# A state-space tile's decay exponents and turned rows made around the preceding tile's product, and tile 0 ahead of the last convolution gates

## The chip, the cores and the metric

The kernel runs on one core of one Trainium2 chip. The metric is the device time of one execution in microseconds (us), taken as the median of several runs. Five engines work side by side on their own queues, each in order, and meet at semaphores: TensorE (PE in the profile, with its weight loads as PEld), VectorE (DVE), ScalarE (ACT), GpSimd (POOL) and SyncE (SP), which issues the transfers.

## The reference, cut to what matters

Four layers of cross attention follow one another on a batch of 4 sequences of 512 rows of 256. Ahead of the first attention stands a state-space block (8 heads of 64, state 128), and this is the part that the change touches:

```python
z, xBC, dt = split(rms(x, norm_w) @ in_proj_w)
dt = softplus(dt + dt_bias)
xBC = silu(conv_b + sum(padded[:, k:k + L, :] * conv_w[:, k] for k in range(4)))
xh, Bm, Cm = split(xBC)                      # 8 heads x 64, 128, 128
h = h * exp(dt * A) + (dt * xh) (x) Bm        # scanned over the rows
y = h @ Cm + D_skip * xh
out = x + rms(y * silu(z), gnorm_w) @ out_proj_w
```

## The kernel before, in words

Each engine's order is written out by hand in one function per engine. The program has three stages. **Stage A** (0 to about 181 us) makes the keys and values of all four layers for 16 tiles of 128 context rows, and between them the convolved inputs `xc` of the state-space block: 24 items of 128 channels by 512 rows, each with a copy (`keep_item`), three multiply-adds on DVE (L1098, `conv`) and a gate on ACT (L714, `silu`). **Stage B** (to about 341 us) is the state-space block in 16 tiles k of 128 rows, k = 4c + b for part c of sequence b. **Stage C** is the attention, begun by the first scores (L1860) as soon as four queries are made.

A tile of stage B does the following on PE: the decay exponents of eight heads (L1648 and L1654, bf16, into two PSUM banks); five transposes and one product of the convolved rows (L1660, L1661, L1662: rows x, B and B times C); the transposes of the preceding tile's gated result (L1484, `turn_last_rows`); from tile 4 on the product of C with the carried state, C·H (L1679); the gate input z (L1685); the out-projection of the preceding tile (L1498); the product inside the tile (L1702, called intra below); and up to tile 11 the new state (L1708). ACT makes the exponentials of the exponents (L777), keeps B and x rows (L788, L789: `xr`), copies the turned rows of the preceding tile (L797: `uT`), scales x by D (L801, eight instructions: `y2`), takes the gate's tanh (L805), scales the rows for the state (L817, eight instructions: `xw`) and squares the result (L825). DVE multiplies weights by B·C (L1243: M), x by the step (L1249: `xdt`), finishes the gate (L1258), adds the preceding tile into the residual (L1266), adds intra (L1278), multiplies by the gate (L1281) and keeps the state (L1284, L1291, L1295). POOL takes the root of the norm and makes the decay operands of two tiles at a time (L591, `head_rows`).

Two sets of buffers, `rooms`, and two sets of four PSUM banks, `bank`, alternate between even and odd tiles. In the kernel before, everything that belongs to tile k stands in tile k's turn of each queue: PE's exponents and x rows are issued behind tile k-1's state product, and ACT's exponentials behind tile k-1's square, which waits for DVE's last product:

```python
act.wait_ge(sem("m_y"), Y_AT[k + 1])
nc.scalar.activation(r.y2, r.y, ACT.Square, ...)   # tile k, and behind it tile k+1's intra_weights()
```

On PE, C·H of tile k waits for these exponentials (`m_E`), since it overwrites the bank that they are read from. Tile 0 begins after the last two gates of stage A, for ACT issues both, then loads the table of Exp (L751), and only then reads tile 0's rows.

Of the kernel before, what the change touches and what calls it, by code (L numbers as in the profile page):

```python
# [16 lines left out]
P = 128  # L17
# [268 lines left out]
def build(nc, x, ctx_in, probs, maskf, pack, kd, vd, out):  # L286
    with ExitStack() as stack:
# [77 lines left out]
        NF = 4  # L365
        xpad = [a1.take(T + CONV - 1) for _ in range(NF)]
        acc = [a1.take(T) for _ in range(NF)]
# [12 lines left out]
        class Room:  # L380
            def __init__(self, at, seg, i):
                self.y, self.y2, self.xdt, self.zt, self.xr, self.xw, uT = (at.take(DI) for _ in range(7))
                self.uT = uT.rearrange("p (k n) -> p k n", k=4)
# [6 lines left out]
        rooms = [Room(Carve(W[:, PLAN["wk0"][0]:PLAN["wprog3"][0]]), seg0, 0), Room(a2, seg1, 1)]  # L390
# [142 lines left out]
        def _(pool):  # L533
# [63 lines left out]
            pool.wait_ge(sem("m_steps"), 25)  # L597
            head_rows(1)
# [59 lines left out]
        def _(act):  # L658
# [25 lines left out]
            def ctx_values(k):  # L684
                act.wait_ge(sem("c_proj"), 4 * k + 3)
                nc.scalar.copy(VS[k % 2][:, 0:384], side[k % 2][0][:, 0:384]).then_inc(sem("c_act"), 1)
# [82 lines left out]

            for k in range(NT):  # L770
                r, X = rooms[k % 2], bank[k % 2]
                def intra_weights():
                    act.wait_ge(sem("m_rows"), 2 * k + 1)
                    if k >= 2:
                        act.wait_ge(sem("m_intra"), k - 1)
                    for i in range(2):
                        ins = nc.scalar.activation(r.seg[:, 4 * i:4 * i + 4, :].rearrange("p g n -> p (g n)"), X[1 + i], ACT.Exp)  # L777
                    ins.then_inc(sem("m_E"), 1)

                if k < NT:  # L780
                    if k:
                        intra_weights()
                    act.wait_ge(sem("m_rows"), 2 * k + 2)
                    if 2 <= k < FT + 2:
                        act.wait_ge(sem("m_state"), k - 1)
                    elif k >= 2:
                        act.wait_ge(sem("m_intra"), k - 1)
                    nc.scalar.copy(r.BG[:, 0, :], X[0][:, 0:NST])  # L788
                    nc.scalar.copy(r.xr, X[3]).then_inc(sem("m_xr"), 1)  # L789
                    if k == 0:  # L790
                        intra_weights()
                        decays()
# [5 lines left out]
                if k < NT:  # L798
                    act.wait_ge(sem("m_xr"), k + 1)
                    for h in range(HM):  # L800
                        ins = nc.scalar.activation(r.y2[:, h * HP:(h + 1) * HP], r.xr[:, h * HP:(h + 1) * HP], ACT.Identity,  # L801
                                                   scale=col("dskip", h))
                    ins.then_inc(sem("m_xD"), 1)
# [8 lines left out]
                    if k < FT:  # L812
                        if k == 0:
                            act.wait_ge(sem("m_dec"), 1)
                        act.wait_ge(sem("m_xdt"), k + 1)
                    for h in range(HM if k < FT else 0):
                        ins = nc.scalar.activation(r.xw[:, h * HP:(h + 1) * HP], r.xdt[:, h * HP:(h + 1) * HP], ACT.Identity,  # L817
                                                   scale=dec[:, 1, k, h:h + 1])
                    if k < FT:
                        ins.then_inc(sem("m_xw"), 1)  # L820
# [181 lines left out]
        def _(dve):  # L1002
# [183 lines left out]
            for k in range(NT):  # L1186
# [31 lines left out]
                else:  # L1218
# [10 lines left out]

            hv = lambda a: a.rearrange("p (h n) -> p h n", h=HM)  # L1230
            for k in range(NT):
                r, X, (c, b) = rooms[k % 2], bank[k % 2], divmod(k, NB)
                if k == 1:
                    dve.wait_ge(sem("m_silu"), NB * XG)
# [5 lines left out]
                if k < NT:  # L1240
                    dve.wait_ge(sem("m_xr"), k + 1)
                    dve.wait_ge(sem("m_E"), k + 1)
# [6 lines left out]
                    nc.vector.tensor_tensor(hv(r.xdt), hv(r.xr), wide(dts[:, 10, k, :], HP), ALU.mult).then_inc(sem("m_xdt"), 1)  # L1249
# [13 lines left out]
                if k:  # L1263
# [4 lines left out]
                                                   ALU.mult, ALU.add).then_inc(sem("m_x1"), 1)  # L1268
                if k == NT - 1:
                    first_stats(2)  # L1270
                    first_stats(3)
                    first_rows(2)
                    first_rows(3)
                if k < NT:
# [14 lines left out]
                    if c == 0:  # L1289
                        dve.wait_ge(sem("m_state"), k + 1)  # L1290
                        nc.vector.tensor_copy(Hst[:, b, :], X[3]).then_inc(sem("m_H"), 1)  # L1291
                    elif k < FT:
# [184 lines left out]
        def _(pe):  # L1477
# [47 lines left out]
            def ctx_values(k):  # L1525
                X, s = side[k % 2], k % 2
                if k == 0:
                    pe.wait_ge(sem("par_v"), 16)
                proj(X[0][:, 0:256], "wv0", cT[s][0], 256)
                proj(X[0][:, 256:384], "wv1", cT[s][0], 128).then_inc(sem("c_proj"), 1)  # L1530
# [59 lines left out]
            for k in range(NT):  # L1590
# [13 lines left out]
                if k < NT - 1:  # L1604
                    items(k, 1)
# [13 lines left out]
            pe.wait_ge(sem("c_act"), NT)  # L1619
# [10 lines left out]
            for k in range(NT):  # L1630
                r, X = rooms[k % 2], bank[k % 2]
                if k == 1:
                    pe.wait_ge(sem("m_dec"), 1)
                    pe.wait_ge(sem("c_dve"), NT)
                    pe.wait_ge(sem("m_fa"), NB * XG)
                c, b = divmod(min(k, NT - 1), NB)
                part = slice(c * P, (c + 1) * P)
                xs = xc[b]
                if k < NT:
                    if k >= 2:  # L1640
                        pe.wait_ge(sem("m_uT"), k - 1)
                        pe.wait_ge(sem("m_x1"), k - 1)
                        pe.wait_ge(sem("m_H" if k < FT + 2 else "m_zs"), k - 1)
                    m, rows = k // 2, slice(k % 2 * 64, k % 2 * 64 + 64)
                    if k == 0:
                        pe.wait_ge(sem("m_steps"), 25)
                    for i in range(2):
                        mm(X[1 + i].rearrange("p (h n) -> p h n", n=P), ident_b, shut.unsqueeze(1).to_broadcast([P, 4, P]),  # L1648
                           start=True, stop=False)
                    pe.wait_ge(sem("m_dAm"), k // 2 + 1)  # L1650
                    if k == 0:
                        pe.wait_ge(sem("m_steps_act"), 5)
                    for i in range(2):
                        ins = mm(X[1 + i], cs_i[rows, m, :], dAm[rows, m % 2, 4 * i:4 * i + 4, :].rearrange("p h n -> p (h n)"),  # L1654
                                 start=False, stop=True)
                    ins.then_inc(sem("m_rows"), 1)
                    if k < NB:
                        pe.wait_ge(sem("m_silu"), XG * (k + 1))
                    for g in range(4):
                        nc.tensor.transpose(X[3][:, g * P:(g + 1) * P], xs[:, g, part], ident)  # L1660
                    nc.tensor.transpose(X[0][:, 0:P], xs[:, 4, part], ident)  # L1661
                    mm(X[0][:, P:2 * P], xs[:, 4, part], xs[:, 5, part], start=True, stop=True).then_inc(sem("m_rows"), 1)  # L1662
                    if k == 0:
# [4 lines left out]
                        ins.then_inc(sem("m_cs"), 1)  # L1668
                def turn_last_rows():
# [28 lines left out]
                if k < NT:  # L1698
# [5 lines left out]
                    ins.then_inc(sem("m_intra"), 1)  # L1704
                    if k < FT:
                        pe.wait_ge(sem("m_xw"), k + 1)
                        pe.wait_ge(sem("m_zs"), k + 1)
                        mm(X[3], r.BG[:, 0, :], r.xw, start=True, stop=True).then_inc(sem("m_state"), 1)  # L1708

# [322 lines left out]
```

## Time and profile before

| what | value |
|---|---|
| runs | 1436.79, 1438.46, 1438.24 us; median 1438.24 us |
| the profiled execution | 1436.45 us, of which the span is 1434.9 us |
| stage A, to the last gate | 0 to 181.3 us |
| stage B, to the first scores | 181.3 to 341.1 us |
| busy over the span | PE 91%, DVE 73%, ACT 72%, POOL 14% |
| chain that ended last | PE 72%, DVE 11%, ACT 9%, issue 6% |

The span runs from the first to the last instruction of the profiled execution; the run's own time is 1.55 us more. A row of the timeline gives the start, the time that the merged instructions took, the engine and the line; "idle before" stands in brackets, with what ended it. "issue" is time in which an engine waited for nothing that the profile shows.

### The profile page before, as it was taken

Reading aid. Unit: us, or ns where it says so; the run is one execution under the profiler, and the core shown is the slowest. Engines: PE = TensorE matmul, PEld = TensorE weight load, DVE = VectorE, ACT = ScalarE, POOL = GpSimd, SP = SyncE. Lnnn points to the kernel's source line nnn. Section 1 sums busy time; section 2 is a strip of 40 time slices with the busy share of each in tenths; the row PEclk is TensorE's granted clock in tenths of the full one; section 3 lists DMA queues with packets and bytes.
Section 4 is the critical chain, followed back from the end, with each engine's and each line's share of the span. In section 5 each row is a group of like instructions: output and inputs, shape, how many; then the busy total and the mean of one; then the engine's idle time right before and its main releaser. Section 6 shows DMA issues by size and latency. Waiting matters only on the chain.

```text
span 1434.9 us, 36575 instructions
## 1 busy us (share of the span) xinstructions
PE 1304.6 (91%) x13656; PEld 982.1 (68%) x13656; DVE 1045.1 (73%) x2335; ACT 1030.6 (72%) x3188; POOL 203.5 (14%) x313
## 2 busy tenths in 40 slices
PE   7999989998999889999988999998899999889855
PEld 6788756665666556677766777776677777667633
DVE  4776756766788788778788887888888788888500
ACT  4565677766778778777777877787787787778532
POOL 2000211111000440000044000003400000350000
PEclk9999999999999999999999999999999999999955
DMA  9232230003121112212111221211122121110100
GB/s 312 79 103 77 78 117 1 1 0 121 52 83 49 54 60 71 64 46 90 58 34 55 65 75 46 89 33 59 34 86 75 42 68 57 60 31 31 45 1 16
DMA packets 69887, 90.47 MB, mean 63 GB/s; under 512 B 5520, under 2 KB 58896, under 8 KB 69328
## 3 DMA queue, kind: packets, MB, share of 16 engines
q1 hardware_dynamic: 69600, 87.87, 18.8%
q8 instruction: 110, 1.80, 0.5%
q14 instruction: 65, 0.53, 0.1%
q0 software_dynamic: 112, 0.26, 0.1%
HBM read 71.33 MB, written 16.78 MB: 61 GB/s over the span
## 4 chain that ended last, share of the span: by engine, by line
PE 72%; DVE 11%; ACT 9%; issue 6%; DMA 1%; SPq 0%; POOL 0%; ACTq 0%; DVEq 0%
PE ps L1484 20%; PE ps L1860 12%; PE ps L1889 9%; PE ps L1498 8%; PE ps L1491 8%; DVE arena L1426 3%; PE ps L1938 3%; PE ps L1843 3%; ACT arena L932 2%; ACT arena L939 2%; PE ps L1561 2%; PE ps L1685 2%; PE ps L1702 2%; DVE arena L1098 2%; ACT R L999 2%
## 5 line engine op out<-in xcount | busy, mean ns | idle before, releaser
L932 ACT ACTIVATE arena<-ps,nmax 128x512 f32<-128x512 f32 x640 | 435.0, 686 | 4.5 <-DVE nmax L1409 1.9
L1484 PE MATMUL ps<-W,arena 128*128 128x128 f32 x2896 | 425.9, 281 | 8.3 <-ACT arena L932 3.3
L1484 PEld LDWEIGHTS ps<-W,arena 128*128 128x128 f32 x2896 | 320.1, 143 | 137.7 <-issue 110.9
L939 ACT COPY arena<-ps 128x512 f32<-128x512 f32 x320 | 187.2, 585 | 157.7 <-PE ps L1484 154.1
L1403 DVE TENSOR_REDUCE nmax<-ps 128x1 f32<-128x512 f32 x320 | 208.4, 684 | 87.7 <-PE ps L1860 51.6
L1426 DVE COPY arena<-ps 128x512 f32<-128x512 f32 x320 | 213.3, 686 | 30.7 <-PE ps L1484 23.3
L1889 PE MATMUL ps<-arena 128*32 128x128 f32 x5120 | 173.0, 276 | 36.7 <-ACT arena L939 36.0
L1860 PE MATMUL ps<-W,arena 32*128 32x512 f32 x1280 | 182.5, 637 | 17.9 <-DVE arena L1426 14.2
L1409 DVE TENSOR_REDUCE nmax<-ps 128x2 f32<-128x1024 f32 x160 | 193.6, 1210 | 0.3
L1889 PEld LDWEIGHTS ps<-arena 128*32 128x32 f32 x5120 | 130.0, 109 | 68.1 <-ACT arena L939 64.3
L545 POOL TENSOR_TENSOR st<-st,W 128x1 f32<-128x1 f32 x80 | 44.2, 553 | 834.1 <-DVE st L1029 824.9
L932 ACT ACTIVATION_READ_ACCUMULATOR arena<-ps,nmax 128x1 f32 x640 | 130.2, 203 | 0.0
L1843 PEld LDWEIGHTS ps<-R,at 128*128 128x128 f32 x612 | 92.5, 190 | 34.4 <-DVE R L1388 23.6
L1843 PE MATMUL ps<-R,at 128*128 128x4 f32 x612 | 95.6, 227 | 3.2 <-DVE R L1388 3.0
L1491 PE MATMUL ps<-arena,W 128*128 128x128 f32 x704 | 97.2, 280 | 1.5 <-ACT arena L756 1.4
L924 ACT ACTIVATE th<-ps 64x4 f32<-64x4 f32 x384 | 64.2, 167 | 45.6 <-PE ps L1843 39.9
L1498 PE MATMUL ps<-W,arena 128*128 128x256 f32 x352 | 93.0, 386 | 1.3 <-ACT arena L832 0.7
L1388 DVE SCALAR_TENSOR_TENSOR R<-th,ps 64x4 f32<-64x4 f32 x384 | 56.3, 147 | 51.6 <-ACT th L924 46.9
L1491 PEld LDWEIGHTS ps<-arena,W 128*128 128x128 f32 x704 | 86.0, 191 | 5.8 <-issue 3.2
L1860 PEld LDWEIGHTS ps<-W,arena 32*128 32x128 f32 x1280 | 52.7, 183 | 35.9 <-issue 20.4
L1498 PEld LDWEIGHTS ps<-W,arena 128*128 128x128 f32 x352 | 60.6, 191 | 9.7 <-issue 3.3
L1498 PE MATMUL ps<-W 128*128 128x256 f32 (+1 forms) x320 | 66.4, 358 | 0.0
(249 smaller groups left out, 1690.8 us busy)
## 6 DMA issues: line engine op xcount, KB each, us to landing
W<-keys SPq DMA_DIRECT2D x48, 512.0 KB, 3.6
arena<-values SPq DMA_DIRECT2D x48, 512.0 KB, 5.2
keys<-W SPq DMA_DIRECT2D x16, 448.0 KB, 3.0
values<-W SPq DMA_DIRECT2D x16, 448.0 KB, 3.6
W<-keys SPq DMA_DIRECT2D x16, 256.0 KB, 2.7
arena<-values SPq DMA_DIRECT2D x16, 256.0 KB, 3.3
W<-in_pack SPq DMA_DIRECT2D x1, 3180.0 KB, 10.2
CX<-in_ctx SPq DMA_DIRECT2D x4, 512.0 KB, 12.2
```

What stands on the lines that cost most here:

```text
L924: nc.scalar.activation(th3[:, :], psR[0:S3, NB * j:NB * (j + 1)], ACT.Tanh, scale=0.5).then_inc(sem("r_th"), 1)
L932: nc.scalar.activation(Pr[:, a, :], ps[:, a, :], ACT.Exp, bias=nmax[:, u % 32:u % 32 + 1], accum_out=den[:, u % 32:u % 32 + 1]).then_inc(s ...
L939: nc.scalar.copy(PT[:, (4 * Q + a) % 8, :, :].rearrange("p k n -> p (k n)"), psT).then_inc(sem("u_ev_act"), 1)
L1403: nc.vector.tensor_reduce(nmax[:, u % 32:u % 32 + 1], ps[:, a, :], AX, ALU.max, negate=True).then_inc(sem("u_mx"), 1)
L1409: nc.vector.tensor_reduce(nmax[:, u % 32:u % 32 + 2], ps[:, 2:4, :], AX, ALU.max, negate=True).then_inc(sem("u_mx"), 1)
L1426: nc.vector.tensor_copy(PT[:, (4 * Q + a) % 8, :, :].rearrange("p k n -> p (k n)"), ps[:, a, :]).then_inc(sem("u_ev_dve"), 1)
L1484: ins = nc.tensor.transpose(dst[:, k * P:(k + 1) * P], src[:, k * P:(k + 1) * P], ident)
L1491: ins = mm(dst[:, g * P:(g + 1) * P], w(wname, KD)[:, kk, g * P:(g + 1) * P], src[:, kk, :], start=kk == 0, stop=kk == KD - 1)
L1498: ins = mm(dst, src[:, kk, :], w(wname, parts)[:, kk, at_col:at_col + n], start=kk == 0, stop=kk == parts - 1)
L1843: mm(psR[:, NB * j:NB * (j + 1)], at2[:, :], R2[:, j, :], start=False, stop=True, skip_group_check=True).then_inc(sem("r_z"), 1)
L1860: ins = mm(ps[:, g, :], qT[b][rows, q, :], Ks[G % 4][rows, l.key_group(q), :], start=True, stop=l is not L0)
L1889: ins = mm(psT[32 * g:32 * g + 32, 0:P], Vs[G % 4][:, kt, first:first + 32], PT[:, (4 * Q + g) % 8, kt, :], start=kt == 0, stop=kt == NCH - 1)
```

## The change

It reorders the queues of stage B and the end of stage A. PE issues tile k+1's decay exponents (`decay_rows`) between tile k's out-projection and intra, and its x rows (`x_rows`) between intra and the state. ACT issues tile k+1's exponentials and copies ahead of tile k's square. At the end of stage A the last context tile's first values go to another bank, its other values (`more_values`) move behind tile 0's rows, and the last two gates are made inside tile 0 and 1 out of Tanh on ACT and two operations each on DVE. The second `head_rows` on POOL waits for tile 0's intra. In tile 0, x times D is one DVE operation in place of eight ACT ones, and ACT scales the state rows before the gate. The rows of each room are laid out in another order, so that these things can overlap.

```diff
-        rooms = [Room(..., seg0, 0), Room(a2, seg1, 1)]
+        rooms = [Room(..., seg0, 0, ("xr", "xdt", "y2", "zt", "y", "uT", "xw")),
+                 Room(a2, seg1, 1, ("y", "uT", "y2", "xdt", "zt", "xr", "xw"))]
+        def values_bank(k):
+            return side[k % 2][0] if k < NT - 1 else item[1]
...
             pool.wait_ge(sem("m_steps"), 25)
+            pool.wait_ge(sem("m_intra"), 1)
             head_rows(1)
...
-            silu(NT - 1, 0)
-            silu(NT - 1, 1)
             nc.scalar.activation(warm[:, :], col("bk3", 0), ACT.Exp)
+            def silu_by_tanh(j):                                   # ScalarE
+                f = number(item_of(NT - 1, j))
+                act.wait_ge(sem("m_fc"), (f + 1) * (CONV - 1))
+                nc.scalar.activation(xc[NB - 1][:, f % XG, :], acc[f % NF], ACT.Tanh, scale=0.5).then_inc(sem("m_gate"), 1)
...
             for k in range(NT):                                    # ScalarE
-                    if k:
-                        intra_weights()
-                    (wait for and copy BG and xr of tile k)
-                    if k == 0:
-                        intra_weights()
-                        decays()
+                    if k == 0:
+                        keep_rows(0)
+                        intra_weights(0)
+                        decays()
                 if k: (uT of tile k-1)
+                    if k == 0:
+                        scaled_rows()      # waits m_dec, c_proj 4 * NT, m_xdt
+                    if k:
+                        through()          # y2, eight instructions
                     act.wait_ge(sem("m_z"), Z_AT[k + 1])
                     nc.scalar.activation(r.zt, X[3], ACT.Tanh, scale=0.5).then_inc(sem("m_zt"), 1)
+                    if k:
+                        scaled_rows()
+                    else:
+                        silu_by_tanh(0)
+                        silu_by_tanh(1)
+                    if k < NT - 1:
+                        intra_weights(k + 1)
+                        keep_rows(k + 1)
                     act.wait_ge(sem("m_y"), Y_AT[k + 1])
                     nc.scalar.activation(r.y2, r.y, ACT.Square, accum_out=r.st[:, 0:1]).then_inc(sem("m2_ss"), 1)
...
+            def silu_by_tanh(j):                                   # VectorE
+                dve.wait_ge(sem("m_gate"), 1 + j)
+                nc.vector.tensor_scalar(t, t, 0.5, 0.5, ALU.mult, ALU.add).then_inc(sem("m_fc"), 1)
+                nc.vector.tensor_tensor(t, t, acc[f % NF], ALU.mult).then_inc(sem("m_silu"), 1)
             for k in range(NT):                                    # VectorE
-                if k == 1:
-                    dve.wait_ge(sem("m_silu"), NB * XG)
+                    if k == 0: xdt first; then M; then y2 = xr * dskip, ctx_values(NT - 1)
+                    (k == 0: silu_by_tanh(0) behind the state's copy; k == 1: silu_by_tanh(1) ahead of adding intra)
...
             for k in range(NT):                                    # TensorE, stage B
-                    (decay exponents and x rows of tile k, k > 0)
+                    if k == 0:
+                        decay_rows(0)
+                        x_rows(0)
+                        (cumulative sums)
+                        more_values(NT - 1)
                 (turn of tile k-1, C.H, z, out-projection of tile k-1)
+                if 0 < k < NT - 1:
+                    decay_rows(k + 1)
                 (intra of tile k)
+                    if 0 < k < NT - 1:
+                        x_rows(k + 1)
                 (state of tile k)
+                if k == 0:
+                    decay_rows(1)
+                    x_rows(1)
```

`decay_rows(k)` waits for `m_uT` (and for k = 1 for `m_dec`, `c_dve`, `m_fa`); `x_rows(k)` waits for `m_uT`, `m_x1` and `m_H` (or `m_zs`) of the tile before the preceding one and, up to tile 3, for the gates (`m_silu`).

## Rows read from the trace of the kernel before

**Rows 1.** Stretch: length, busy us (instructions) of PE, PEld, DVE, ACT, POOL, clock, DMA

```profile
200.00:320.00 120.00, 115.40 (x576) 75.73 (x575) 78.67 (x119) 85.14 (x282) 19.00 (x31) 1.00 0.00 1
```

**Rows 2.** Timeline of tile 5: start us, us, engine line

```profile
230.50 1.12 PE L1679 MATMUL ps<-SS,arena 128*128 128x512 f32 x2
...
231.43 2.04 ACT L801 ACTIVATE arena<-arena,W 128x64 f32<-128x64 f32 x8
231.46 1.88 PE L1685 MATMUL ps<-W,CX 128*128 128x512 f32 x4
...
233.18 1.89 PE L1498 MATMUL ps<-W 128*128 128x256 f32 x8
...
234.90 1.89 PE L1702 MATMUL ps<-arena 128*128 128x64 f32 x16
...
236.63 1.08 PE L1708 MATMUL ps<-arena,BG 128*128 128x512 f32 x2
236.91 0.69 DVE L1278 TENSOR_TENSOR arena<-arena,ps 128x512 f32<-128x512 f32 x1 [1.22 <-PE ps L1702]
...
237.55 0.59 PE L1648 MATMUL ps<-UT 128*128 128x512 bf16 x2
...
237.63 0.69 DVE L1281 TENSOR_TENSOR arena<-arena 128x512 f32<-128x512 f32 x1
...
238.35 0.63 ACT L825 ACTIVATE arena<-arena 128x512 f32<-128x512 f32 x1 [2.48 <-DVE arena L1281]
238.61 0.66 PE L1660 MATMUL ps<-W,arena 128*128 128x128 f32 x4
...
238.98 1.06 ACT L777 ACTIVATE arena<-ps 128x512 f32<-128x512 f32 x2
...
239.44 0.60 PE L1484 MATMUL ps<-W,arena 128*128 128x128 f32 x4
```

**Rows 3.** The chain that ended last: start us, us, what

```profile
240.10 1.12 PE ps L1679 x2
...
318.46 0.44 PE ps L1484 x4
```

**Rows 4.** Timeline: intra of tiles 0, 3, 13 and 14

```profile
186.93 1.90 PE L1702 MATMUL ps<-W,arena 128*128 128x64 f32 x16
...
215.77 1.90 PE L1702 MATMUL ps<-arena 128*128 128x64 f32 x16
...
312.14 1.89 PE L1702 MATMUL ps<-arena 128*128 128x64 f32 x16
...
322.18 1.89 PE L1702 MATMUL ps<-W,arena 128*128 128x64 f32 x16
```

**Rows 5.** Timeline from the end of stage A to tile 0

```profile
172.83 4.20 POOL L591 TENSOR_TENSOR dAm<-UT,W 128x1024 bf16<-128x1024 bf16 x2 [15.00 <-DVE UT L1172]
...
181.29 1.28 ACT L751 ACT_TABLE_LOAD   x1
...
184.51 1.22 DVE L1243 TENSOR_TENSOR arena<-arena,ps 128x1024 f32<-128x1024 f32 x1 [3.24 <-ACT arena L777]
```

**Rows 6.** The chain that ended last, over the last convolution items

```profile
175.31 2.28 DVE arena L1098
...
179.86 0.76 DVE arena L1098
```

**Rows 7.** Busy time and granted clock from 183.4 to 186.8 us, columns as in rows 1

```profile
183.40:186.80 3.40, 3.32 (x4) 1.46 (x5) 1.82 (x2) 3.27 (x12) 0.00 (x0) 0.50 0.92 293
```

**Rows 8.** Timeline from tile 14 to the first scores

```profile
328.34 0.60 PE L1484 MATMUL ps<-W 128*128 128x128 f32 x4
...
335.93 0.41 DVE L1034 TENSOR_SCALAR arena<-RES,st 128x256 f32<-128x256 f32 x1 [0.44 <-POOL st L545]
...
337.18 0.61 PE L1484 MATMUL ps<-W,arena 128*128 128x128 f32 x4
...
341.09 1.14 PE L1860 MATMUL ps<-W,arena 32*128 32x512 f32 x8 [0.56 <-ACT arena L762]
```

More of the change, by code:

```diff
@@ L365, in build @@
         NF = 4
+        acc = [a1.take(T) for _ in range(NF)]
         xpad = [a1.take(T + CONV - 1) for _ in range(NF)]
-        acc = [a1.take(T) for _ in range(NF)]
         early = xc[NB - 1][0:1, :, :].rearrange("p g t -> p (g t)")
@@ L380, in build, with __init__ @@
         class Room:
-            def __init__(self, at, seg, i):
-                self.y, self.y2, self.xdt, self.zt, self.xr, self.xw, uT = (at.take(DI) for _ in range(7))
-                self.uT = uT.rearrange("p (k n) -> p k n", k=4)
+            def __init__(self, at, seg, i, order):
+                rows = {name: at.take(DI) for name in order}
+                self.y, self.y2, self.xdt, self.zt = rows["y"], rows["y2"], rows["xdt"], rows["zt"]
+                self.xr, self.xw = rows["xr"], rows["xw"]
+                self.uT = rows["uT"].rearrange("p (k n) -> p k n", k=4)
                 self.seg = seg.rearrange("p (h n) -> p h n", h=HM)
@@ L685, in ctx_values @@
                 act.wait_ge(sem("c_proj"), 4 * k + 3)
-                nc.scalar.copy(VS[k % 2][:, 0:384], side[k % 2][0][:, 0:384]).then_inc(sem("c_act"), 1)
+                nc.scalar.copy(VS[k % 2][:, 0:384], values_bank(k)[:, 0:384]).then_inc(sem("c_act"), 1)
             def keep_xT(b):
@@ L798, in _, with scaled_rows, through @@
                 if k < NT:
[L799 to L803, printed above, removed]
+                    def scaled_rows():
+                        if k < FT:
+                            if k == 0:
+                                act.wait_ge(sem("m_dec"), 1)
+                                act.wait_ge(sem("c_proj"), 4 * NT)
+                            act.wait_ge(sem("m_xdt"), k + 1)
+                        for h in range(HM if k < FT else 0):
+                            ins = nc.scalar.activation(r.xw[:, h * HP:(h + 1) * HP], r.xdt[:, h * HP:(h + 1) * HP], ACT.Identity,
+                                                       scale=dec[:, 1, k, h:h + 1])
+                        if k < FT:
+                            ins.then_inc(sem("m_xw"), 1)
+                    if k == 0:
+                        scaled_rows()
+                    def through():
+                        act.wait_ge(sem("m_xr"), k + 1)
+                        for h in range(HM):
+                            ins = nc.scalar.activation(r.y2[:, h * HP:(h + 1) * HP], r.xr[:, h * HP:(h + 1) * HP], ACT.Identity,
+                                                       scale=col("dskip", h))
+                        ins.then_inc(sem("m_xD"), 1)
+                    if k:
+                        through()
                     act.wait_ge(sem("m_z"), Z_AT[k + 1])
@@ L1241, in _ @@
                     dve.wait_ge(sem("m_xr"), k + 1)
+                    if k == 0:
+                        nc.vector.tensor_tensor(hv(r.xdt), hv(r.xr), wide(dts[:, 10, k, :], HP), ALU.mult).then_inc(sem("m_xdt"), 1)
                     dve.wait_ge(sem("m_E"), k + 1)
@@ L1268, in _ @@
                                                    ALU.mult, ALU.add).then_inc(sem("m_x1"), 1)
+                if k == 1:
+                    silu_by_tanh(1)
                 if k == NT - 1:
@@ L1628, in first_q, with decay_rows @@
                 proj_T(first_bank(b)[:, D:], "wq0", first_xT_of[b], L0.groups).then_inc(sem("L0_q"), 1)
-            for k in range(NT):
-                r, X = rooms[k % 2], bank[k % 2]
+            def decay_rows(k):
+                X = bank[k % 2]
                 if k == 1:
@@ L1635, in _, with x_rows @@
                     pe.wait_ge(sem("m_fa"), NB * XG)
+                if k >= 2:
+                    pe.wait_ge(sem("m_uT"), k - 1)
+                m, rows = k // 2, slice(k % 2 * 64, k % 2 * 64 + 64)
+                if k == 0:
+                    pe.wait_ge(sem("m_steps"), 25)
+                for i in range(2):
+                    mm(X[1 + i].rearrange("p (h n) -> p h n", n=P), ident_b, shut.unsqueeze(1).to_broadcast([P, 4, P]),
+                       start=True, stop=False)
+                pe.wait_ge(sem("m_dAm"), k // 2 + 1)
+                if k == 0:
+                    pe.wait_ge(sem("m_steps_act"), 5)
+                for i in range(2):
+                    ins = mm(X[1 + i], cs_i[rows, m, :], dAm[rows, m % 2, 4 * i:4 * i + 4, :].rearrange("p h n -> p (h n)"),
+                             start=False, stop=True)
+                ins.then_inc(sem("m_rows"), 1)
+            def x_rows(k):
+                X, (c, b) = bank[k % 2], divmod(k, NB)
+                xs, part = xc[b], slice(c * P, (c + 1) * P)
+                if k >= 2:
+                    pe.wait_ge(sem("m_uT"), k - 1)
+                    pe.wait_ge(sem("m_x1"), k - 1)
+                    pe.wait_ge(sem("m_H" if k < FT + 2 else "m_zs"), k - 1)
+                if k < NB:
+                    pe.wait_ge(sem("m_silu"), XG * (k + 1))
+                for g in range(4):
+                    nc.tensor.transpose(X[3][:, g * P:(g + 1) * P], xs[:, g, part], ident)
+                nc.tensor.transpose(X[0][:, 0:P], xs[:, 4, part], ident)
+                mm(X[0][:, P:2 * P], xs[:, 4, part], xs[:, 5, part], start=True, stop=True).then_inc(sem("m_rows"), 1)
+            for k in range(NT):
+                r, X = rooms[k % 2], bank[k % 2]
                 c, b = divmod(min(k, NT - 1), NB)
@@ L1639, in _ @@
                 if k < NT:
[L1640 to L1644, printed above, removed]
-                    if k == 0:
[L1646 to L1662, printed above, removed]
+                    if k == 0:
+                        decay_rows(0)
+                        x_rows(0)
                     if k == 0:
```

66 lines of the change are left out of this document (37 added, 29 removed).

## The prediction

> **What bounds the kernel now.** I read the engines' busy time by stretch first, then the chain of work that ended last, then the timeline of one tile in each regime, and last the two ends of the stage. Over the middle of stage B, PE is busy 115.4 of 120 us, DVE 78.7 and ACT 85.1 [rows 1]: PE is nearly the bound. The reader is to see how little of a tile is left to win in the middle, and that the two ends are another matter.
>
> The timeline of tile 5 [rows 2] gives PE's steps from start to start: C·H 0.96 (230.50 to 231.46), z 1.72, out-projection 1.72, intra 1.73, state 0.92, exponents 1.06 (237.55 to 238.61), x rows 0.83; the turn takes 0.44 [rows 3]. That is 9.38 us of PE work. The next C·H starts at 240.10 [rows 3], so the tile takes 9.60. The 0.22 us is a wait: DVE ends its product (L1281), ACT squares it (L825), and only then come the exponentials (L777), for which C·H waits.
>
> In the last tiles there is no state product, so PE has less to do, and yet intra of tiles 13 and 14 stand 10.04 us apart [rows 4]: there the exponentials come even more plainly last. From tile 14's intra to its turn are 6.16 us (322.18 to 328.34) [rows 4, 8].
>
> At the head, tile 0's x rows lie ready while ACT waits for the last convolution, does its gate and loads a table of 1.28 us [rows 5]; M starts at 184.51 [rows 5], intra at 186.93 [rows 4].
>
> **The change in the steady tiles.** Nothing is removed from PE; two groups are moved. What then sets the pace is the loop through DVE. From intra's start to the end of L1281 are 238.32 - 234.90 = 3.42 us [rows 2]; the turn of these rows must follow, with a weight load first. I take 0.2 us for that (estimate: the 0.12 between the end of intra on PE, 236.79, and DVE's start at 236.91, and a little for the load), so 3.63. In that time PE has intra, x rows and state, 3.48, so it waits 0.15. From the turn to the next intra lie 0.44 + 0.96 + 1.72 + 1.72 + 1.06 = 5.90. A tile of 4 to 11 takes 9.53, I take 9.54, against 9.60: almost nothing, as PE's own 9.38 is its floor. In tiles 1 to 3 there is no C·H: 5.90 - 0.96 + 3.63 = 8.57, I take 8.58. From tile 13 on C·H stands ahead of the turn and moves into the DVE wait (1.73 + 0.83 + 0.96 = 3.52 < 3.63), so tiles 13 and 14 come 8.58 after one another, against 10.04.
>
> **Do ACT and DVE keep up?** ACT's 85.1 us over 12.5 tiles are 6.8 us a tile, DVE's 6.3 [rows 1], both below 8.58. The waits that the moved work adds are: ACT's copy of xr behind x rows, with the square and uT queued behind it. x rows end 2.7 us after intra starts, the two copies some 0.8 later (estimate from ACT's load), at 3.5: just when the square's input is there (3.42). uT follows 0.8 later, at 4.3, about when the turn ends (4.2), and the out-projection needs it at 5.8. z of the next tile needs xr at 4.07. So the margins are 0.5 us or more. x rows wait for the residual sum of two tiles back, which DVE makes 2 us earlier by my layout. If a margin goes, the tile grows by the excess.
>
> **The head.** The last six convolution operations end at 180.62. The second of them began at 175.31 and took 2.28 us, the last took 0.76 [rows 6]; POOL ran its two L591 from 172.83 to 177.03 [rows 5]. With the second L591 moved behind tile 0's intra, the first operation still ends near 175.3 and five at 0.76 follow: 179.05. The Trainium skill (SBUF — State Buffer, Who interferes with whom) says that a VectorE instruction with two SBUF inputs contends with a GpSimd instruction that reads SBUF; by that rule the moved L591 can block L1281 of tile 0 instead. The rows allow both, and the turn of tile 0 is late enough for it, as follows.
>
> DVE now does xdt (0.68, half of M's 1.22 and a little [rows 5]) at 179.05 and M at 179.7 to 180.9. ACT has its table by about 176.7 and the exponentials by 178.5, PE its z by 180.9. So DVE's order sets the head: intra of tile 0 at 181.0, not 186.93. The clock stood at 0.50, 1.2 GHz, from 183.4 to 186.8 [rows 7], after PE had stood idle until ACT had copied tile 0's rows, which came behind the table load; that gap goes, and I count no half clock.
>
> Behind it, tile 0 pays for what it took in: ACT scales the state rows (2.04, as eight of L801 [rows 2]) to 181.8, then the gate's tanh and two more (0.6 each), DVE finishes the gate at 183.0, PE the state at 184.1, exponents and x rows of tile 1 by 186.1; ACT's xr at 187.1, then z 187.15, uT 188.4, out-projection 188.9, exponents 190.6, intra of tile 1 at 191.7: 10.7 us for this tile. L1281 of tile 0 may end at 185.4 with POOL's lock, 0.7 before the turn at 186.1. The four new DVE operations are at most 0.82 each (twice the 0.41 of L1034 at half the width [rows 8]) and as little as 0.4; they lie in DVE's wait for intra.
>
> **The tail.** The turn of tile 14 comes 3.63 after intra instead of 6.16: 2.5 us. From there the same chain runs to the first scores, except that the normed rows of the last two sequences (L1034 at 335.93, ending 336.34) lie behind DVE's own work. They have 0.84 us of slack to the turn at 337.18 [rows 8], and DVE's part comes only some 0.9 sooner; so 1.6 of the 2.5 is kept: 17.3 us from intra of tile 14 to L1860, against 18.9 [rows 4, 8].
>
> **The sum.** Intra of tile 0 at 181.0. Tiles 0 to 3: 10.7 + 2 × 8.58 = 27.9, against 28.84 [rows 4], so tile 3 at 208.9. To tile 12, nine at 9.54: 294.7. Tiles 13 and 14: 311.9. First scores at 329.2, against 341.09: 11.9 us, of which 5.9 at the head, 1.0 in tiles 0 to 3, 0.5 in the middle, 2.9 in tiles 13 and 14 and 1.6 at the tail. Everything after it hangs on semaphores of this stage and moves with it. The profiled execution would have a span of 1423.0 and a time of 1424.6 (1.55 around the span). The median of the runs is 1.8 above the profiled one, so 1426.3; I take 1426.5.
>
> **Rivals.**
>
> *The order costs more than it saves in the tiles (0.17).* A real queue has waits that I laid out too tightly: 0.25 us more in each of 15 tiles is 3.8 us, and 2 us more at tile 0 because ACT does its three tanh and the exponentials in one row. For it speaks that ACT sits 0.0 to 0.5 us from the path four times. Against it, ACT's load is only 6.8 of 8.58. It gives 1426.5 + 5.8 = 1432.3.
>
> *GpSimd's lock falls on the path (0.08).* The same page, quoted above, would have L591 block DVE in every second tile. In this layout L591 starts about 1.7 after the turn, beside M and then xdt; xdt would end near 4.1 and not 3.0, and xw, with state behind it, wants it at 3.8, so ACT slips by 0.3 and nothing waits. If POOL came 1 us later in each of six tiles, the state would be late by about 0.5 and tile 0 by 1.2: 4.2 us, giving 1430.7.
>
> *The clock falls in tile 0 all the same (0.05).* PE waits there up to 0.7 us by my layout; if it waits as long as before, 3.4 us run at half rate and cost 1.7 [rows 7], plus the wait: about 1430.
>
> *Slower (0.03).* ACT's square and uT stand behind the copy of xr, hence behind x rows, hence behind DVE's residual sum of the preceding tile. DVE has 2 us of margin there. From 2.8 us of delay on, each tile grows by 0.8 and the whole gain is gone after 15 tiles; at 3.1 it is 1.1 a tile, 16.5 in all, and gives 1443. DVE's load of 6.3 us a tile speaks against it.
>
> *It moves nothing (0.04).* PE is 96% busy in the middle, and what is won at the head is waited for later: that needs a transfer or a POOL step that sets the first scores. None of the rows shows one; it gives 1438.
>
> The forecast itself has 0.63, with 1424.0 to 1429.0 as its own range. The lower bound is PE's floor: 9.38 and 8.5 a tile take off another 1.7 (9 × 0.16 + 4 × 0.08), and the full 2.5 at the tail 0.9, together 1423.9. The range that takes in the lock and the tile rival is 1423.8 to 1432.5. A measurement of this kernel tells some 0.2%, 2.9 us, from no change. Faster by more has 0.63 + 0.17 + 0.08 + 0.05 = 0.93, less a little for mishaps together: 0.92; within it 0.05; slower 0.03.
>
> **What the changed profile would show.** Intra starts 9.54 apart in tiles 4 to 12 and 8.58 in tiles 2, 3, 13 and 14, with PE idle only before the turn; the last convolution operation ends at 179; intra of tile 0 at 181; no clock of 0.50 near it; the first scores at 329. The forecast is wrong if the spacing in the middle is 9.8 or more, if ACT's square waits for nothing while PE waits for uT or xr, or if the first scores wait for a landing.

## The result, and the profile after

The changed kernel takes 1422.97 us (median of 4 runs, 1422.70 to 1423.08) against 1437.51 for the kernel before in the same rounds (1436.50 to 1438.46): a ratio of 0.9897, 95% interval 0.9885 to 0.9909. I had said 1426.5 and a range from 1423.8: the direction and the places are right, the gain of 14.5 us is larger than the 11.7 I gave, and the time lies 0.8 us under the range. The kernel before's runs fall into two groups, 1436.2 to 1436.9 and 1437.9 to 1438.8 us (a single one came at 1440.45), while the changed kernel's eight runs all lie in 1422.7 to 1423.1; the upper group's mean granted clock is 0.969 to 0.972 and the lower one's 0.971 to 0.973, which overlap, and no run shows what parts them.

The profiled execution took 1422.86 us, span 1421.2, against 1436.45 and 1434.9. All of the gain is there when the attention begins: the first scores start at 327.08 instead of 341.09 (14.0 us), and what follows them takes 1094.1 us instead of 1093.8.

The starts of intra and of the first scores, read from the timelines, set beside what I had laid out. A step runs from one intra's start to the next; "to tile 5" names it by the tile it ends at, "of tile 0" by the tile it starts from:

| | before | forecast | after |
|---|---|---|---|
| intra of tile 0 | 186.93 | 181.0 | 180.79 |
| tile 0 to tile 3 | 28.84 | 27.9 | 27.80 |
| each step to tiles 5 to 12 | 9.60 | 9.54 | 9.43 |
| intra of tile 12 | 302.11 | 294.7 | 293.42 |
| steps to tiles 13 and 14 | 10.04 | 8.58 | 8.57 |
| intra of tile 14 to first scores | 18.91 | 17.3 | 16.52 |
| first scores | 341.09 | 329.2 | 327.08 |

The middle, the timeline of tile 8 after; it answers to [rows 2] (L1768 is intra, L1713 to L1715 the x rows, L1776 the state, L1530 the turn, L1743 C·H, L1749 z, L1544 the out-projection, L1325 DVE's last product, L787 the exponentials):

```profile
255.69 2.00 PE L1768 MATMUL ps<-W,arena 128*128 128x64 f32 x16
255.79 1.09 ACT L787 ACTIVATE arena<-ps 128x512 f32<-128x512 f32 x2 [0.19 <-PE ps L1699]
257.52 0.61 PE L1713 MATMUL ps<-W,arena 128*128 128x128 f32 x4
...
258.30 1.02 PE L1776 MATMUL ps<-W,BG 128*128 128x512 f32 x2
...
258.51 0.69 DVE L1325 TENSOR_TENSOR W<-W 128x512 f32<-128x512 f32 x1
...
259.26 0.66 PE L1530 MATMUL ps<-W 128*128 128x128 f32 x4
259.75 1.02 PE L1743 MATMUL ps<-SS,arena 128*128 128x512 f32 x2
...
260.61 1.88 PE L1749 MATMUL ps<-W,CX 128*128 128x512 f32 x4
260.92 1.90 POOL L598 TENSOR_TENSOR dAm<-UT,W 128x1024 bf16<-128x1024 bf16 x1
261.58 1.78 DVE L1291 TENSOR_TENSOR arena<-arena,UT 128x512 f32<-128x512 f32 x1
262.33 1.89 PE L1544 MATMUL ps<-W 128*128 128x256 f32 x8
```

The exponentials now run beside intra and end at 256.88, 2.9 us ahead of the C·H that overwrites their bank. The turn follows L1325 by 0.06 us (ends 259.20, turn 259.26). And L1291 (xdt) takes 1.78 us instead of 0.68, because POOL's L598 holds it. PE's share from 200 to 320 us, columns as in [rows 1], has risen from 115.4 to 119.3 of 120:

```profile
200.00:320.00 120.00, 119.26 (x609) 78.36 (x609) 87.48 (x130) 91.80 (x287) 20.14 (x33) 1.00 0.00 1
178.00:186.00 8.00, 7.46 (x38) 4.53 (x37) 7.68 (x12) 5.00 (x15) 1.90 (x1) 1.00 0.33 115
```

The second row is the new head: the granted clock is 1.00 there, where [rows 7] had 0.50. The head's timeline, against [rows 5] and [rows 6]:

```profile
172.75 1.90 POOL L598 TENSOR_TENSOR dAm<-UT,W 128x1024 bf16<-128x1024 bf16 x1 [15.00 <-DVE UT L1202]
...
173.31 5.70 DVE L1128 SCALAR_TENSOR_TENSOR arena<-arena,W 128x512 f32<-128x512 f32 x6
...
180.79 2.00 PE L1768 MATMUL ps<-W,arena 128*128 128x64 f32 x16 [0.25 <-DVE arena L1281]
...
182.94 1.90 POOL L598 TENSOR_TENSOR dAm<-UT,W 128x1024 bf16<-128x1024 bf16 x1 [8.29 <-PE ps L1768]
...
183.62 1.76 DVE L1325 TENSOR_TENSOR W<-W 128x512 f32<-128x512 f32 x1
```

Convolution ends at 179.0, intra waits for DVE's M, and the lock has moved to L1325 of tile 0, all as laid out. The tail, against [rows 8]:

```profile
322.60 0.41 DVE L1064 TENSOR_SCALAR arena<-RES,st 128x256 f32<-128x256 f32 x1
...
323.16 0.41 PE L1530 MATMUL ps<-W,arena 128*128 128x128 f32 x2
323.45 0.41 DVE L1064 TENSOR_SCALAR arena<-RES,st 128x256 f32<-128x256 f32 x1 [0.44 <-POOL st L552]
...
323.61 1.60 ACT L767 ACTIVATE arena<-ps,W 128x128 f32<-128x128 f32 x4 [1.72 <-PE ps L1530]
...
323.92 0.44 PE L1530 MATMUL ps<-W,arena 128*128 128x128 f32 x2 [0.35 <-DVE arena L1064]
...
327.08 1.14 PE L1931 MATMUL ps<-W,arena 32*128 32x512 f32 x8 [0.56 <-ACT arena L773]
```

The two turns are now 0.76 us apart; ACT starts on the first at 323.61, before the second has its rows.

### The profile page after: what moved, and what is told of

Same layout as the page of the kernel before. It is cut to its first block, busy times and chain, and to the rows that moved or that the text cites. A ratio compares the mean times of both kernels' runs of the same rounds, so it can differ in the third digit from the quotient of the medians.

```text
span 1421.2 us, 36574 instructions
## 1 busy us (share of the span) xinstructions
PE 1301.6 (92%) x13656; PEld 979.1 (69%) x13656; DVE 1051.9 (74%) x2340; ACT 1034.3 (73%) x3180; POOL 203.8 (14%) x313
## 4 chain that ended last, share of the span: by engine, by line
PE 75%; DVE 9%; ACT 8%; issue 5%; DMA 1%; SPq 0%; POOL 0%; ACTq 0%; DVEq 0%
PE ps L1530 21%; PE ps L1931 12%; PE ps L1960 10%; PE ps L1544 8%; PE ps L1537 8%; DVE arena L1472 3%; PE ps L2009 3%; PE ps L1914 3%; ACT arena L962 2%; ACT arena L969 2%; PE ps L1612 2%; PE ps L1768 2%; PE ps L1749 2%; ACT R L1029 2%; DVE arena L1128 2%
## 5 line engine op out<-in xcount | busy, mean ns | idle before, releaser
L1530 PE MATMUL ps<-W,arena 128*128 128x128 f32 x2896 | 426.5, 281 | 8.8 <-ACT arena L962 3.6
L1530 PEld LDWEIGHTS ps<-W,arena 128*128 128x128 f32 x2896 | 319.6, 143 | 143.2 <-issue 110.5
L1544 PE MATMUL ps<-W,arena 128*128 128x256 f32 x352 | 93.0, 386 | 1.3 <-ACT arena L862 0.7
L1544 PEld LDWEIGHTS ps<-W,arena 128*128 128x128 f32 x352 | 60.6, 191 | 9.7 <-issue 3.3
L1544 PE MATMUL ps<-W 128*128 128x256 f32 (+1 forms) x320 | 66.5, 358 | 0.0
```

The lines of the kernel that those rows point to most:

```text
L1530: ins = nc.tensor.transpose(dst[:, k * P:(k + 1) * P], src[:, k * P:(k + 1) * P], ident)
L1544: ins = mm(dst, src[:, kk, :], w(wname, parts)[:, kk, at_col:at_col + n], start=kk == 0, stop=kk == parts - 1)
```

## The experiments

Each is an edit of the changed kernel, or of e8 in one case. The times are medians of 4 runs, and the changed kernel run again beside the last ones took 1422.85 us (1422.81 to 1423.01), which is the measure for the small differences:

> The changed kernel itself once more, on the chip and in the rounds of e10, as the measure for differences of half a microsecond: 1422.9 to 1423.1 by both theories; more than 0.5 us away from that would make the small differences of e7, e8 and e10 unreadable.

### Which half of the reordering carries the gain

ScalarE's half undone (e2):

```diff
+                    if k: intra_weights(k); keep_rows(k)       # at the head of tile k
-                    if k < NT - 1:
-                        intra_weights(k + 1)
-                        keep_rows(k + 1)                       # ahead of the square
```

> The changed kernel with ScalarE's half undone: the exponentials and row copies of tile k+1 stand behind tile k's square again, while TensorE still issues the exponents and x rows around the product. My theory (the exponentials' place on ScalarE is what the tile waits for): TensorE now carries the exponents inside the loop and still waits for the exponentials, so tiles 4 to 11 take about 10.7 us instead of 9.43, tiles 1 to 3 about 10.5 instead of 8.50, tiles 13 and 14 about 11.2 instead of 8.57; the kernel takes about 1447, slower than the kernel before. Rival (TensorE's order carries the gain): tiles within 0.3 us of the changed kernel's and a time below 1428.

Measured: 1451.53 us, ratio 1.0096 to the kernel before (1.0079 to 1.0113). The steps are 10.48 (to tiles 2 and 3), 10.76 (5 to 12), 11.20 and 12.89 (13 and 14). The timeline of e2 shows the wait in the middle, 1.07 us before C·H:

```profile
249.41 0.63 ACT L855 ACTIVATE W<-W 128x512 f32<-128x512 f32 x1 [3.64 <-DVE W L1325]
...
250.04 1.06 ACT L787 ACTIVATE arena<-ps 128x512 f32<-128x512 f32 x2
...
251.16 1.12 PE L1743 MATMUL ps<-SS,arena 128*128 128x512 f32 x2 [1.07 <-ACT arena L787]
```

TensorE's order alone is worse than nothing: the exponents now lie inside the loop, and the square still stands before the exponentials. The kernel is slower than I had said, 1451.5 and not 1447: the step to tile 14 is 12.89 and not 11.2, and the first scores come 19.0 us after its intra, where the changed kernel takes 16.52. What makes the last tiles so long was not looked into.

TensorE's half undone (e3):

```diff
-                if 0 < k < NT - 1:
-                    decay_rows(k + 1)                          # ahead of intra
-                    if 0 < k < NT - 1:
-                        x_rows(k + 1)                          # behind intra
+                if k < NT - 1: decay_rows(k + 1); x_rows(k + 1)   # behind the state
```

> The changed kernel with TensorE's half undone: decay exponents and x rows of tile k+1 are issued behind tile k's state product again, while ScalarE still does the exponentials ahead of the square. My theory (in the middle TensorE's own work is the floor, so its order hardly matters there; it matters where the gate input waits for the copied x rows): tiles 4 to 11 take 9.40 to 9.45 us as in the changed kernel, tiles 1 to 3 about 9.2 instead of 8.50, tiles 13 and 14 about 8.75 instead of 8.57; the kernel takes 1425 to 1426. Rival (both halves are needed everywhere): tiles of 4 to 11 go back to 9.60 and tiles 13 and 14 to 10.0, time about 1430.

Measured: 1424.72 us (1424.56 to 1424.86), ratio 0.9908. Steps: 9.28 (to tiles 2 and 3), 9.36 (5 to 12), 8.88 (13 and 14). The time and the middle steps are a little under what I had expected (1425 to 1426, 9.40 to 9.45). In the middle TensorE's old order is even 0.07 us a tile better:

```profile
248.58 1.08 PE L1772 MATMUL ps<-arena,BG 128*128 128x512 f32 x2
...
249.57 0.69 DVE L1325 TENSOR_TENSOR arena<-arena 128x512 f32<-128x512 f32 x1
...
251.38 0.60 PE L1530 MATMUL ps<-W,arena 128*128 128x128 f32 x4
...
252.45 0.51 PEld L1749 LDWEIGHTS ps<-W,arena 128*128 128x128 f32 x2 [0.35 <-ACT W L798]
```

L1325 ends at 250.26 and the turn comes at 251.38, behind TensorE's own work, so nothing waits for DVE. But 9.36 is not yet TensorE's floor: the weight load of z (L1749) waits 0.35 us for ACT's copied x rows, and from C·H's start (251.82) to z's (252.76) are 0.94 us, where the changed kernel has 0.86.

Both halves undone, only the new head left (e4, both edits above together):

> The changed kernel with both halves undone, so that only the new head (tile 0 ahead of the last gates) is left. My theory: intra of tile 0 at 180.8 as in the changed kernel, the tiles at the old 9.31, 9.60 and 10.04 us, and the kernel about 5 us faster than before (about 1432.5). Rival (the head's gain is handed back in tile 0 and 1, which took in the gates and the last values): less than 3 us faster than before.

Measured: 1431.86 us (1430.73 to 1432.89), ratio 0.9958 (0.9943 to 0.9973). Intra of tile 0 at 180.78, the step of tile 0 10.55 (10.21 before), the others 9.31, 9.60 and 10.04 as in the kernel before, first scores at 335.27, 5.8 us sooner. The head gives 5.8 of the 14.0 and the two reorderings 8.2; the rival (handed back) falls.

The first scores also part the 8.2. With the new head alone they start at 335.27, with ScalarE's order added at 329.14 (e3), with TensorE's added as well at 327.08: 6.1 us and 2.1 us. TensorE's share is made in the steps to tiles 2 and 3 (9.28 to 8.50), to 13 and 14 (8.88 to 8.57) and in the tail (17.74 to 16.52); the step of tile 0 (9.73 to 10.79) and the middle take part of it back. Without ScalarE's order, TensorE's makes the first scores 18.3 us later (e2 against e4).

### What sets the head

GpSimd's second head_rows at once (e1), and the last two gates ahead of tile 0 (e5):

```diff
-            pool.wait_ge(sem("m_intra"), 1)                    # e1
+            silu(NT - 1, 0); silu(NT - 1, 1)                   # e5: ScalarE, before the Exp table
-                        silu_by_tanh(0); silu_by_tanh(1)       # e5: on ScalarE and on VectorE
```

> The changed kernel with one line out: GpSimd's second head_rows no longer waits for tile 0's intra, so it runs beside the last convolution again. My theory (VectorE's order sets the head, and GpSimd's lock was what stretched it): the last six convolution operations take about 7.2 us again instead of 5.70, intra of tile 0 starts at about 182.3 instead of 180.79, and the whole kernel is 1.3 to 1.6 us longer than the changed one (about 1424.4). VectorE's last product of tile 0 (L1325, 1.76 in the changed kernel) goes back to 0.69 without paying anything. Rival (ScalarE's table and exponentials set the head): intra of tile 0 moves by less than 0.4 us.

> The changed kernel with the last two convolution gates back ahead of tile 0, as two Silu on ScalarE and then the table of Exp; the Tanh pair and VectorE's four operations are out. My theory (the gates with their wait and the table load kept ScalarE from tile 0's rows): x rows of tile 0 are copied at about 181.4, intra of tile 0 starts at about 184.4 instead of 180.79; tile 0 then gives some 1 us back, so that the kernel is 2.5 to 3.6 us longer than the changed one (about 1426). Rival (VectorE's order sets the head and the gates' place does not matter): under 1 us longer.

Measured: e1 1424.31 us, intra of tile 0 at 182.36; e5 1426.18 us (1425.83 to 1426.66), intra at 184.16, the step of tile 0 10.96 and not shorter. In e1 the convolution is stretched again:

```profile
173.36 7.21 DVE L1127 SCALAR_TENSOR_TENSOR arena<-arena,W 128x512 f32<-128x512 f32 x6
...
182.36 2.00 PE L1767 MATMUL ps<-W,arena 128*128 128x64 f32 x16 [1.77 <-DVE arena L1280]
```

Its last product of tile 0 takes 0.69 us again and the step of tile 0 is 10.79, as in the changed kernel: there the lock on that product costs nothing.

Of the 6.1 us at tile 0's intra, 1.6 are the moved GpSimd work and 3.4 the gates with their table load, if the two simply add up; 1.2 remain. (Intra of tile 0 stands between 180.76 and 181.19 in runs that share this head, so each share is good to some 0.4.) No run takes the rest by itself, but the gate input z of tile 0 shows much of it, first in the kernel before and then in e5, where ACT also stands late:

```profile
183.48 3.62 PE L1685 MATMUL ps<-W,arena 128*128 128x512 f32 x4 [4.57 <-ACT W L789]
```

```profile
181.92 1.98 PE L1744 MATMUL ps<-W,arena 128*128 128x512 f32 x4 [3.05 <-ACT W L800]
```

Before, PE had stood idle 4.57 us and z ran at a granted clock of 0.50, in e5 it had stood idle 3.05 us and ran at 1.00. From M's start to intra are 2.42 us before and 1.28 in e5: before, xdt came behind M (0.60 us more to its end), and intra began another 0.60 later, behind the slow z, where e5 takes 0.06.

### The lock between GpSimd and VectorE

Moved from xdt to later work (e6), and onto the last product (e11):

```diff
                     pool.wait_ge(sem("m_rows"), 2 * k + 1)
+                    pool.wait_ge(sem("m_xdt"), k + 1)          # e6
+                    pool.wait_ge(sem("m_intra"), k + 1)        # e11
                     head_rows((k + 3) // 2)
```

> The changed kernel, with GpSimd's head_rows of every second tile waiting until VectorE has done its xdt. In the changed kernel xdt (L1291) took 2.19 and 1.78 us beside it instead of 0.69. My theory (the lock falls into VectorE's and ScalarE's slack): xdt takes 0.69 everywhere, y plus y2 (L1304, two SBUF inputs) is stretched instead, and tile spacing stays within 0.05 us, the kernel within 0.5 us of the changed one. Rival (the lock costs): each second tile is 0.3 to 1 us shorter, the kernel 2 to 6 us faster.

> The changed kernel, with GpSimd's head_rows of every odd tile waiting for that tile's intra, as the one of tile 0 does, so that its lock meets VectorE's last product (L1325), for which the turn waits. My theory (the lock is free only where VectorE has slack, and here it has none): L1325 takes about 1.76 us in tiles 1, 3, 5, 7, 9 and 11 instead of 0.69, each of these six tiles is 1.0 to 1.1 us longer, and the kernel 6.0 to 6.6 us longer than the changed one (about 1429.3). Rival (the product in the two-input form is stretched only beside long reads, or TensorE's own work covers it): under 2 us longer.

Measured: e6 1422.99 us, every xdt back near 0.68, the sum of the two halves of y (L1304, in e6 L1305) stretched to as much as 1.43 instead, and the steps the same to 0.01: the lock is free in the changed kernel. e11 1429.83 us (1429.68 to 1429.91), 7.0 us more than the changed kernel and a little more than I had said (6.0 to 6.6); the steps of the six odd tiles are 9.65, 10.50, 10.85, 10.50, 10.50, 10.50. In tile 5, the longest, GpSimd began 2.49 us after intra's start and not 2.14 as in tile 3. Tile 3 of e11:

```profile
211.84 1.90 POOL L598 TENSOR_TENSOR dAm<-UT,W 128x1024 bf16<-128x1024 bf16 x1 [5.46 <-PE ps L1769]
212.46 1.83 DVE L1326 TENSOR_TENSOR arena<-arena 128x512 f32<-128x512 f32 x1
...
214.35 0.66 PE L1531 MATMUL ps<-W,arena 128*128 128x128 f32 x4 [1.01 <-DVE arena L1326]
```

POOL ends at 213.74 and DVE's product at 214.29, 0.55 later, which is less than the 0.69 that it takes alone: it stood still until POOL's whole instruction was over, with only some 0.14 us of its own time (estimate, 0.69 less 0.55) outside that wait. The same instruction costs nothing beside xdt and 1.1 us or more beside the last product. The Trainium skill (SBUF — State Buffer, SBUF: two separate sides) calls the shared port pair an exclusive lock in which the loser blocks fully; the trace agrees, but for those 0.14 us.

### Tile 0, and the tail

TensorE's exponents and x rows of tile 1 ahead of tile 0's state (e7), and head_rows behind L1325 as well (e8):

```diff
+                    if k == 0: decay_rows(1); x_rows(1)        # e7, e8: ahead of the state product
-                if k == 0: decay_rows(1); x_rows(1)            # e7, e8: behind it
-            pool.wait_ge(sem("m_intra"), 1)                    # e8
+            pool.wait_ge(sem("m_y"), Y_AT[1])                  # e8
```

> The changed kernel with TensorE's exponents and x rows of tile 1 ahead of tile 0's state product instead of behind it. My theory: TensorE waits 0.4 us there for the gate, and the copy of tile 1's x rows, for which its gate input waits, comes about 1.5 us earlier; then the turn of tile 0 (VectorE's product, stretched by the lock to 185.4) is next, so intra of tile 1 is 0.8 us earlier than 191.58 and the kernel about 0.8 us faster than the changed one. Rival (the chain at tile 0 runs through the out-projection's uT on ScalarE): no gain.

> As e7, and GpSimd's second head_rows waits for VectorE's last product of tile 0 instead of for intra, so that the lock does not stretch that product. My theory: the product takes 0.69 instead of 1.76, the turn of tile 0 comes a further 0.9 us earlier, intra of tile 1 at about 189.9 and the kernel 1.5 to 1.7 us faster than the changed one, the fastest of all. Rival (something else, such as ScalarE's copies, is next): the same time as e7.

Measured: e7 1421.61 us (1421.34 to 1421.84), the step of tile 0 9.64 instead of 10.79; e8 1421.59 us (1421.52 to 1421.69), the step 9.54. e7 gained more than I had said (1.3 us, not 0.8): besides the earlier turn, z no longer waits for ACT's copy of tile 1's x rows and starts 5.14 us after tile 0's intra instead of 6.18. e8 gained nearly nothing more, so its theory falls. In e8 L1325 is short again, but the turn comes at once behind the state product, which now ends last:

```profile
183.69 0.69 DVE L1325 TENSOR_TENSOR W<-W 128x512 f32<-128x512 f32 x1
...
184.58 1.02 PE L1779 MATMUL ps<-W,BG 128*128 128x512 f32 x2
...
185.44 0.60 PE L1530 MATMUL ps<-W 128*128 128x128 f32 x4
```

The old order of e3 in the middle only, on top of e8 (e10):

```diff
-                if 0 < k < NT - 1:
+                if 0 < k < NT - 1 and not (3 <= k <= 10):      # decay_rows and x_rows as in the change
+                    if 3 <= k <= 10: decay_rows(k + 1); x_rows(k + 1)   # behind the state
```

> The kernel e8 with TensorE's order of the kernel before in tiles 3 to 10 alone (exponents and x rows behind the state), where e3 took 9.36 us a tile against 9.43. My theory (there the turn waits 0.07 us for VectorE if x rows alone stand ahead of it, and not at all if the exponents stand there too): tiles 4 to 11 take 9.36 us, the kernel 0.4 to 0.6 us less than e8, about 1421.1, the fastest. Rival (the order's changeover costs as much as it saves): no difference from e8.

Measured: 1421.88 us. The steps to tiles 5 to 10 are 9.36, as they should be, but the way in and out costs it: 7.75 and 9.63 going in (8.50 and 9.36 in e8), 10.42 coming out (9.44). From tile 2 to tile 11 it takes 83.94 us, e8 83.89. No gain; e7 and e8 stay the fastest, 1.3 us under the changed kernel.

Both turns of the tail behind the later rows (e9):

```diff
+            pe.wait_ge(sem("pre_nrm"), 4)
             for b in FIRST_AT[NT - 1]:
                 first_turn(b)
```

> The changed kernel, with TensorE's turns of the last two first-queries (first_turn of sequences 2 and 3) both waiting for the later of the two normed rows, as my prediction's tail assumed. In the changed kernel the two turns are 0.76 us apart (323.16 and 323.92) and only the second waits for VectorE. My theory (the tail kept nearly all of its 2.5 us because ScalarE starts on the first sequence's turned rows while the second's are still being made): the pair starts at about 323.9, the first scores 0.5 to 0.8 us later than 16.52 after intra of tile 14, the kernel 0.5 to 0.8 us longer. Rival (something else, such as the second sequence's copies, sets the first scores): under 0.2 us.

Measured: 1424.68 us (1423.68 to 1425.63). The first scores come 17.48 us after intra of tile 14 instead of 16.52, so 0.96 later and more than the 0.5 to 0.8 that I had expected; the profiled run, 1423.68, is 0.9 above the changed kernel's profiled 1422.81. The pair of turns now starts once, and ACT only behind it:

```profile
324.20 0.63 PE L1530 MATMUL ps<-W,arena 128*128 128x128 f32 x4 [0.92 <-DVE arena L1064]
...
324.65 1.50 ACT L767 ACTIVATE arena<-ps,W 128x128 f32<-128x128 f32 x4 [2.68 <-PE ps L1530]
```

## Why the prediction was right and where it was wrong

The direction and the mechanism held; three terms of the sum were too long. Of the 3.5 us between 1426.5 and 1422.97, some 1.8 are the step from the profile to the median, 1.0 the steady tiles, 0.8 the tail and 0.3 the head with tiles 0 to 3, less some 0.4 by which what follows the first scores grew.

**What bounds the kernel, and the exponentials behind the square:** right. e2 against e3 shows it directly: with ScalarE's order undone the kernel is slower than before, with TensorE's undone it is only 1.9 us longer than the changed kernel. TensorE's half is worth 2.1 us at the first scores, but only behind ScalarE's.

**The head:** right to 0.2 us. DVE's order sets it (e1: the convolution stretched by 1.5 us, intra 1.6 later), the lock moves to L1325, the half clock is gone. Before, the half clock had held back the intra of tile 0 by some 0.5 us; this is read from the traces and was not tried by itself.

**Tile 0:** 10.7 forecast, 10.79 measured; with the lock hidden (e1) and z waiting for ACT's copied x rows as laid out (187.15 forecast, 186.97 measured).

**The steady tiles:** the mechanism held, barely: the turn follows DVE's product by 0.06 us, but the wait for it is small, as the state's step takes 0.96 us (258.30 to 259.26) where it takes 0.91 in e3 with nothing waiting for DVE. The size was off: 9.54 for 9.43, over nine steps 1.0 us. The term for C·H was too long. I took 0.96 us from [rows 2] as the length from C·H's start to z's. But there the weight load of z stood waiting for ACT's copied x rows, as the timeline of the kernel before shows in tile 5:

```profile
231.14 0.51 PEld L1685 LDWEIGHTS ps<-W,CX 128*128 128x128 f32 x2 [0.34 <-ACT arena L789]
```

After, those rows are long ready, and the length is 0.86 (259.75 to 260.61):

```profile
260.19 0.19 PEld L1749 LDWEIGHTS ps<-W,CX 128*128 128x128 f32 x1 [0.24 <-issue]
```

So my floor of 9.38 was no floor either: e3 goes to 9.36. The turn behind DVE was too long as well, 0.2 for a measured 0.06. Two terms were too short and take part of it back: from intra's start to the end of L1325 are 3.51 us and not 3.42, and the turn's own step is 0.49 and not 0.44.

**The tail:** wrong by 0.8 us. I let both turns wait for the later of the two normed rows. The rows themselves came as laid out: the later ones end 13.30 us after tile 14's intra (323.86) instead of 14.16, 0.9 sooner. But the turns are separate instructions, and ACT and the query products begin on the first. e9 makes them wait together and gets 17.48, where I had 17.3.

**From the profile to the median:** this put the time outside the range. On the profiled executions the gain was 13.6 us, and there my range would have held it: the lower bound of 1423.8 less the 1.8 us that I had added for the median is 1422.0, and the profiled time is 1422.86. The step that failed is "the median of the runs is 1.8 above the profiled one": I carried this over from the kernel before, whose profile came from the lower group of its runs and whose median from the upper one. In the changed kernel the median is 0.1 us above the profiled run (1422.97 and 1422.86). Why the runs of the kernel before part into two groups stays open.

**The rivals:** the tiles' margins held (only the step of tile 0 is longer than laid out, by 0.1 us). The lock lies off the path, as e6 shows. What it costs on the path is 7.0 us, more than the 4.2 I had worked out for a late POOL. The clock did not fall. That it moves nothing fell with the first scores, 14.0 us sooner. The slower case has a real neighbour in e2, but by the other route: the exponentials late, not the x rows.

## What to carry to other kernels

Look for the instruction that stands behind a wait in its queue without needing what the wait is for: here an exponential behind a square. Moving it in its own queue gave 6.1 of the 8.2 us that the two reorderings are worth; the matching reorder on the engine that waits gave 2.1 more, and alone made it 18 us slower. When a kernel's stage becomes bound by one engine, take its step lengths from rows where its queue was full, for those behind a wait are too long. And take profile and median from the same group of runs before adding their difference to a sum.

## What the runs showed that I had not expected

A VectorE operation with two SBUF inputs that begins beside GpSimd's instruction of 1.90 us ends 0.55 us after GpSimd's own end, wherever in it it began: in the changed kernel xdt (L1291) at 205.49, 0.25 us into it (2.19 us long instead of 0.68), and at 261.58, 0.66 us into it (1.78), and in e6 the sum of the halves of y, 1.36 us into it (1.08):

```profile
264.15 1.08 DVE L1305 TENSOR_TENSOR arena<-arena 128x512 f32<-128x512 f32 x1
```

So it costs VectorE 0.4 to 1.5 us. An operation with one of its inputs in PSUM is not held: L1243 in tile 5 of the kernel before began at 231.12, 0.70 us into GpSimd's instruction, and took its usual 1.22. What the kernel pays is between nothing (e6) and 1.1 to 1.4 us a tile (e11), by place alone.
